# Latent attention on eight cores: a third buffer for doubled q and stacked k, two units weighted together, two tiles of probabilities added by VectorE

**Profile.** The page is one execution under the profiler, slowest core; times in us unless marked ns, Lnnn a source line. Parts: engine busy times, 40 slices in busy tenths (PEclk is TensorE's granted clock), DMA queues, the critical chain, the costliest instruction groups (busy, mean ns, idle before and its releaser), DMA issues. The chain is left out here.

```text
span 658.6 us, 6910 instructions; the slowest of 8 cores (653.2 to 658.6 us)
## 1 busy us (share of the span) xinstructions
PE 565.0 (86%) x2302; PEld 277.2 (42%) x2302; DVE 437.6 (66%) x814; ACT 280.4 (43%) x462; POOL 332.9 (51%) x158
## 2 busy tenths in 40 slices
PE   1757899798799879869987996999998997999885
PEld 0434453343354334324433542444334454544453
DVE  7658579679269647926973792664127768888475
ACT  2545444344334424533442443343443312788621
POOL 9300858759567846855785776676961200000000
PEclk9957999899989979998997999899997899999999
DMA  8092811820740271073017106200000000000000
GB/s 215 36 204 92 190 65 43 188 77 1 168 127 1 49 175 65 0 158 112 1 33 159 65 0 145 48 1 1 1 0 0 1 0 1 0 1 1 1 1 16
DMA packets 15957, 40.27 MB, mean 61 GB/s; under 512 B 3617, under 2 KB 6049, under 8 KB 15922
## 3 DMA queue, kind: packets, MB, share of 16 engines
q1 hardware_dynamic: 15922, 39.83, 24.2%
HBM read 6.20 MB, written 0.26 MB: 10 GB/s over the span
## 5 line engine op out<-in xcount | busy, mean ns | idle before, releaser
L575 POOL TENSOR_TENSOR prob_sum<-prob_sum,probs 128x1024 f32<-128x1024 f32 x92 | 245.2, 2666 | 85.8 <-ACT probs L649 79.7
L649 ACT ACTIVATE probs<-ps_s 128x512 f32<-128x512 f32 x256 | 146.5, 597 | 188.3 <-PE ps_s L829 185.2
L721 DVE TENSOR_REDUCE maxima<-ps_p 128x1 f32<-128x512 f32 x224 | 146.6, 683 | 117.8 <-PE ps_p L868 116.4
L837 PE MATMUL ps_o<-probs,v_tm 128*64 128x512 f32 x512 | 143.2, 639 | 0.0
L868 PE MATMUL ps_p<-k_hi_lo,q_hi_twice 128*128 128x512 f32 x224 | 101.4, 467 | 29.3 <-issue 22.9
L828 PE MATMUL ps_s<-q_hi_twice,k_hi_lo 128*128 128x512 f32 x256 | 115.8, 452 | 6.1 <-DMA q_lo_shift<-shift_fm 3.1
L829 PE MATMUL ps_s<-q_lo_shift,k_hi_one 128*128 128x512 f32 x256 | 104.4, 408 | 0.0
L828 PEld LDWEIGHTS ps_s<-q_hi_twice,k_hi_lo 128*128 128x128 f32 x256 | 50.7, 198 | 85.4 <-ACT probs L649 68.9
L868 PEld LDWEIGHTS ps_p<-k_hi_lo,q_hi_twice 128*128 128x128 f32 x224 | 43.0, 197 | 89.9 <-issue 67.3
L575 POOL TENSOR_TENSOR prob_sum<-probs 128x1024 f32<-128x1024 f32 x16 | 38.8, 2422 | 69.1 <-ACT probs L649 69.1
L1703 POOL TENSOR_TENSOR rest_fm<-h_fm_e,x_fm 128x256 f32<-128x256 f32 x2 | 1.4, 724 | 129.4 <-DVE h_fm_e L1732 129.4
(11 more groups left out here) (274 smaller groups left out, 637.0 us busy)
## 6 DMA issues: line engine op xcount, KB each, us to landing
swapped<-rot SPq DMA_DIRECT2D x30, 256.0 KB, 2.4
q_hi_twice<-swapped SPq DMA_DIRECT2D x28, 256.0 KB, 4.4
k_hi_lo<-rot SPq DMA_DIRECT2D x16, 256.0 KB, 5.9
q_lo_shift<-rot SPq DMA_DIRECT2D x16, 256.0 KB, 7.0
k_hi_lo<-swapped SPq DMA_DIRECT2D x14, 256.0 KB, 5.4
k_hi_one<-swapped SPq DMA_DIRECT2D x14, 256.0 KB, 7.4
q_hi_twice<-q_hi_twice SPq DMA_DIRECT2D x4, 256.0 KB, 4.1
x_tm<-in_x SPq DMA_DIRECT2D x2, 256.0 KB, 2.8
```

The lines of the kernel that those rows point to most:

```text
L575: pool.tensor_tensor(prob_sum[c][:], first[:], probs[u % 4][:], ALU.add).then_inc(added, 1)
L649: act.activation(probs[u % 4][:, h], ps_s[:, i % BANKS], ACT.Exp, scale=DH ** -0.5).then_inc(exp_done, 1)
L721: dve.tensor_reduce(maxima[:, c, j:j + 1], ps_p[:, bank], AX.X, ALU.max).then_inc(prep_read[bank], 1)
L837: last = pe.matmul(ps_o[own[h], :], t.v_tm[:, k], probs[u % 4][:, h], start=(k == 0), stop=(k == TT - 1))
```

**Timings so far.**

| what | value |
|---|---|
| time before, median of 3 runs | 660.51 us (659.76 to 662.27) |
| the profiled execution | 660.43 us, span 658.6 us on its slowest core |
| PE busy | 565.0 us (86%) |
| DVE busy | 437.6 us (66%) |
| POOL busy | 332.9 us (51%) |
| ACT busy | 280.4 us (43%) |
| mean granted TensorE clock of the slowest core | 0.936 |
| transpose of the maxima, third step after the first and seventh | 223.06 us and 451.3 us, so 57.1 us a step |
| DVE busy, 171.20:223.10 and 223.10:236.40 | 36.62 us of 51.9, 2.55 us of 13.3 |

**Task.**

```python
# x: (4, 1024, 128); H = 16 heads of DH = 64
h = layernorm(x) * ln_scale + ln_bias
q = (h @ w_down_q.T) @ w_up_q.T      # (b, H, s, DH)
k = (h @ w_down_kv.T) @ w_up_k.T
v = (h @ w_down_kv.T) @ w_up_v.T
q, k = rope(q), rope(k)
scores = q @ k.T / sqrt(DH)          # (b, H, s, s), s = 1024
out = (softmax(scores) @ v) @ w_out.T + x
```

**Change tried.** Doubled q and stacked k (`q_hi_twice`, `k_hi_lo`) get a third buffer, so that their copies no longer wait for the scores of the pair two before; the other copies still do. The value vectors are weighed for two units at once, at every odd unit. The maxima stand in four of five slots from slot 3 on. The last step of the maxima is a reduction in place of an elementwise maximum. Of the eight tiles of probabilities of a chunk, VectorE adds tiles 4 and 5 together into `pair_sum` (in the memory of `h_fm`), and GpSimd adds that sum, so that it makes 6 additions and not 7. Slots of the sums, the output, the rotation's low parts and the scaling move. A smaller scratch area for DMA makes room.

```diff
-            self.maxima = [0] * 6 + [1, 1, 1] + [1, 1, 2] * 2 + [1, 1, 1] + [1, 1, 0] * 6 + [1, 1, 2, 1, 1]
-            self.maxima += [0] * (3 * UNITS - len(self.maxima))
+            self.maxima = [0] * 3 + [1, 1, 1, 1, 0] * 7 + [1, 1, 1, 1] + [0] * 6
             self.turn, self.project = 42, {11: [(0, 0)], 12: [(0, 1)], 14: [(1, 0)], 15: [(1, 1)]}
-            self.vector = rope_at(n + 2, (18, 21, 24, 27, 30, 33), (43, 45))
+            self.vector = rope_at(n + 2, (18, 21, 24, 27, 30, 33), (36, 43))
             self.act = {4: [("take", n + 2, 0)], 5: [("take", n + 2, 1)], 9: [("hi", n + 2, 0)], 12: [("hi", n + 2, 1)]}
...
+            if 2 * n + i < 2 * PAIRS - 1 and n >= 0:
+                self.vector.setdefault(PAIR_AT[i], []).append(("pair_add", 2 * n + i))
...
+def added_with(k):
+
+    return k - (k >= PAIR_TILES[1])
...
-SUMS_AT, OUT_AT = (6, 29), (18, 39)
+ADDS, PAIR_TILES, PAIR_AT = 6, (4, 5), (19, 44)
+SUMS_AT, OUT_AT = (11, 35), (21, 46)
 LAST_SUMS_AT, LAST_OUT_AT = (6, 33), (18, 43)
 FIRST_LANE_AT = 47
 LAST_SUMMED = 3
-SCALE_AT = (3, 10)
+SCALE_AT = (4, 12)
...
+LAST_SCALE_AT = (3, 10)
 
 
 BANKS = 3
+AHEAD = 3
...
-    q_hi_twice = [[sb(f"q_hi_twice{p}{h}", [P, S], F32R) for h in range(2)] for p in range(2)]
-    k_hi_lo = [[sb(f"k_hi_lo{p}{h}", [P, S], F32R) for h in range(2)] for p in range(2)]
+    q_hi_twice = [[sb(f"q_hi_twice{p}{h}", [P, S], F32R) for h in range(2)] for p in range(AHEAD)]
+    k_hi_lo = [[sb(f"k_hi_lo{p}{h}", [P, S], F32R) for h in range(2)] for p in range(AHEAD)]
...
+    pair_sum = t.h_fm[:].rearrange("p (h q) -> p h q", h=2)
+    pair_added = sem("b_pair_added")
...
-            p = m % 2
+            p, wide = m % 2, m % AHEAD
...
             sp.wait_ge(hi_done, 2 * m + 1)
-            if m >= 2:
-                sp.wait_ge(qk_done, 2 * UNITS * (m - 1))
+            if m >= AHEAD:
+                sp.wait_ge(qk_done, 2 * UNITS * (m - AHEAD + 1))
             (q_hi, k_hi), (q_lo, k_lo) = ([x[:].bitcast(F32) for x in xs] for xs in (swapped if m else first_hi, rot))
             for h in range(2):
-                sp.dma_start(raw(q_hi_twice[p][h], own[h]), q_hi[own[h]]).then_inc(kept_placed[h], 16)
...
             sp.wait_ge(lo_done, 2 * (m + 1))
+            for h in range(2):
+                sp.dma_start(raw(k_hi_lo[wide][h], other[h]), k_lo[own[h]]).then_inc(lo_placed[h], 16)
             if m < 2:
                 sp.wait_ge(const_set, CONSTS)
-            for h in range(2):
-                sp.dma_start(raw(k_hi_lo[p][h], other[h]), k_lo[own[h]]).then_inc(lo_placed[h], 16)
+            else:
+                sp.wait_ge(qk_done, 2 * UNITS * (m - 1))
...
+                    if k == PAIR_TILES[0]:
+                        scales(n, u)
+                        continue
+                    if k == PAIR_TILES[1]:
+                        pool.wait_ge(pair_added, 2 * n + c + 1)
+                        second = pair_sum
+                    else:
+                        pool.wait_ge(exp_done, 2 * (UNITS * n + u + 1))
+                        second = probs[u % 4][:]
                     if k > 1:
-                        pool.wait_ge(added, 7 * (2 * n + c) + k - 1)
+                        pool.wait_ge(added, ADDS * (2 * n + c) + added_with(k) - 1)
...
-                    pool.tensor_tensor(prob_sum[c][:], first[:], probs[u % 4][:], ALU.add).then_inc(added, 1)
-                    for i in range(2):
-                        if n >= 1 - i and u == SCALE_AT[i]:
-                            scale(2 * n - 1 + i)
+                    pool.tensor_tensor(prob_sum[c][:], first[:], second, ALU.add).then_inc(added, 1)
+                    scales(n, u)
...
-                    act.wait_ge(added, 7 * (before // TT) + max(before % TT, 1))
+                    chunk, tile = divmod(before, TT)
+                    if tile in PAIR_TILES and chunk < 2 * PAIRS - 1:
+                        act.wait_ge(pair_added, chunk + 1)
+                    else:
+                        act.wait_ge(added, ADDS * chunk + added_with(max(tile, 1)))
...
-            dve.tensor_tensor(shift_tm[:], maxima[:, 0], maxima[:, 1], ALU.max).then_inc(max_done, 1)
+            dve.tensor_reduce(shift_tm[:], maxima[:].rearrange("p c j -> p j c"), AX.X, ALU.max).then_inc(max_done, 1)
+
+        def pair_add(chunk):
+            u = chunk * TT + PAIR_TILES[1]
+            dve.wait_ge(exp_done, 2 * (u + 1))
+            if chunk > 0:
+                dve.wait_ge(added, ADDS * (chunk - 1) + added_with(PAIR_TILES[1]))
+            dve.tensor_tensor(pair_sum, probs[(u - 1) % 4][:], probs[u % 4][:], ALU.add).then_inc(pair_added, 1)
...
-            pe.matmul(ps_s[:, bank], k_hi_lo[p][h][:, keys], q_hi_twice[p][h][:, q], start=True, stop=False)
+            pe.matmul(ps_s[:, bank], k_hi_lo[wide][h][:, keys], q_hi_twice[wide][h][:, q], start=True, stop=False)
...
-                if n >= 0 and u >= 2:
-                    weigh(n, u - 2)
-                elif n > 0:
-                    weigh(n - 1, UNITS - 2 + u)
+                if u % 2 and UNITS * n + u >= 3:
+                    for before in (3, 2):
+                        weigh(*divmod(UNITS * n + u - before, UNITS))
                 work_in(3 * u + 2)
```

More of the change, by code:

```diff
@@ L26 @@
 CORES = 8
+DMA_SCRATCH = 1024
 P = 128
@@ L190, in project_inputs @@
     n_tm = t.n_tm = sb("n_tm", [P, TT, D])
-    h_fm = sb("h_fm", [P, S])
+    h_fm = t.h_fm = sb("h_fm", [P, S])
     wd = sb("wd", [P, 2, P])
@@ L357, in __init__ @@
                 self.vector.setdefault(3 * (UNITS - TT + k) + 2, []).append(("add_late", k))
-        self.act, self.vector = ({k: [x for x in v if x[0] in ("normalise", "add_y", "add_late") or x[1] < PAIRS] for k, v in w.items()}
+        self.act, self.vector = ({k: [x for x in v if x[0] in ("normalise", "add_y", "add_late", "pair_add") or x[1] < PAIRS] for k, v in w.items()}
                                  for w in (self.act, self.vector))
@@ L489, in sync @@
         for m in range(PAIRS):
-            p = m % 2
+            p, wide = m % 2, m % AHEAD
             sp.wait_ge(hi_done, 2 * m + 1)
-            if m >= 2:
-                sp.wait_ge(qk_done, 2 * UNITS * (m - 1))
+            if m >= AHEAD:
+                sp.wait_ge(qk_done, 2 * UNITS * (m - AHEAD + 1))
             (q_hi, k_hi), (q_lo, k_lo) = ([x[:].bitcast(F32) for x in xs] for xs in (swapped if m else first_hi, rot))
             for h in range(2):
-                sp.dma_start(raw(q_hi_twice[p][h], own[h]), q_hi[own[h]]).then_inc(kept_placed[h], 16)
+                sp.dma_start(raw(q_hi_twice[wide][h], own[h]), q_hi[own[h]]).then_inc(kept_placed[h], 16)
             for h in range(2):
-                sp.dma_start(raw(q_hi_twice[p][h], other[h]), q_hi[own[h]]).then_inc(kept_placed[h], 16)
+                sp.dma_start(raw(q_hi_twice[wide][h], other[h]), q_hi[own[h]]).then_inc(kept_placed[h], 16)
             sp.wait_ge(hi_done, 2 * (m + 1))
@@ L504, in sync @@
                     sp.dma_start(k_halves[h][other[h]].bitcast(F32), k_hi[own[h], 0:QC]).then_inc(half_placed[h], 16)
-                sp.dma_start(raw(k_hi_lo[p][h], own[h]), k_hi[own[h]]).then_inc(kept_placed[h], 16)
+                sp.dma_start(raw(k_hi_lo[wide][h], own[h]), k_hi[own[h]]).then_inc(kept_placed[h], 16)
             sp.wait_ge(lo_done, 2 * (m + 1))
+            for h in range(2):
+                sp.dma_start(raw(k_hi_lo[wide][h], other[h]), k_lo[own[h]]).then_inc(lo_placed[h], 16)
             if m < 2:
                 sp.wait_ge(const_set, CONSTS)
-            for h in range(2):
-                sp.dma_start(raw(k_hi_lo[p][h], other[h]), k_lo[own[h]]).then_inc(lo_placed[h], 16)
+            else:
+                sp.wait_ge(qk_done, 2 * UNITS * (m - 1))
             for h in range(2):
@@ L560, in scale, with scales @@
             pool.tensor_tensor(o_norm[:], o_raw[:], recip[:], ALU.mult).then_inc(norm_done, 1)
+        def scales(n, u):
+            for i in range(2):
+                if n >= 1 - i and u == (LAST_SCALE_AT if n == PAIRS - 1 else SCALE_AT)[i]:
+                    scale(2 * n - 1 + i)
         for n in range(PAIRS):
@@ L567, in gpsimd @@
                     u = c * TT + k
-                    pool.wait_ge(exp_done, 2 * (UNITS * n + u + 1))
+                    if k == PAIR_TILES[0]:
[7 more added lines that the diff above has]
+                        second = probs[u % 4][:]
                     if k > 1:
-                        pool.wait_ge(added, 7 * (2 * n + c) + k - 1)
+                        pool.wait_ge(added, ADDS * (2 * n + c) + added_with(k) - 1)
                     elif n > 0:
@@ L766, in add_late @@
             dve.tensor_tensor(prob_sum[0][:], first[:], probs[u % 4][:], ALU.add).then_inc(late_added, 1)
-        parts = {"add_late": add_late, "sin": rope_sin, "cos": rope_cos, "add": rope_add, "lo": lo, "normalise": normalise, "add_y": add_y}
```

(11 more changed lines are left out.)

**Predicted.** The prediction took TensorE to bound the eight attention steps. Gains of about 65 us in idle time, clock, weighing and maxima, less 30 us of waits for VectorE, left about 35 us: 625 us, range 606 to 643.

**Effect.** The kernel now needs 2.0% more time.

The changed kernel takes 674.08 us (median of 4 runs, 672.88 to 675.61), the kernel before 660.32 us (4 runs, 659.76 to 662.27): a ratio of 1.0204, 95% interval 1.0171 to 1.0238. It is 13.8 us slower. A few executions ran with one die at a lower granted clock and took longer, and all times here are medians of the others. The profiled execution has a span of 673.8 us on its slowest core, at a mean granted clock of 0.924 (before: 658.6 us at 0.936).

What follows compares the result with a forecast made beforehand.

Steps and rivals of the forecast that it cites:

- the third buffer lets those copies leave in mid-step: At each attention step's start: copies of doubled q and stacked k leave mid-step, removing most of 22.9 us TensorE idle time.
- the 22.9 us of idle time: TensorE's idle time ahead of the next pair's first maxima, waiting for doubled q and stacked k; most of it should go.
- the 15 to 20 us of clock: After each such wait TensorE's granted clock was 0.50 for at least 5.6 us; six or seven of these cost 15 to 20 us.
- the 65 us: Whole expected gain in attention: idle time, slow clock, weighing in twos and the wait for the elementwise maximum, together about 65 us.
- the weighing, put at 18 us: TensorE weighing two units together: some 60 fewer changes between scores and weighing and back, about 0.3 us each, 18 us saved.
- the last step of the maxima: TensorE's wait of 1.67 us for the elementwise maximum should mostly go in six steps, 8 us saved.
- the 30 us set against them: Slots 18 to 36: VectorE needs some 26 us, TensorE alone about 19; TensorE waits 5 us in each of six steps.
- 3.5 us at seven boundaries: How the idle time ahead of the maxima was spread: about 3.5 us at each of seven boundaries between steps.
- some 2.8 us a step for the slow clock: TensorE after the wait at a step's start: granted clock 0.50 for at least 5.6 us, costing some 2.8 us.
- The prediction's way to the other side: VectorE, slowed by sharing memory with GpSimd, paces the whole step and lowers TensorE's clock: 668 us; slower by over 0.5%: 0.04.

**Why the prediction was wrong.**

The prediction was 625 us, 606 to 643, with 93% for faster; the kernel went from 660.3 to 674.1 us.

**The main cause.** The change gives the copies of doubled q and stacked k a third buffer, but leaves them where they were in SyncE's queue: behind the write of the previous pair's shift row (its maxima, turned into a row of `q_lo_shift`), which waits for the turned maxima near the end of the step. So they don't leave in mid-step but 2.14 us after the turn (TensorE's transpose of the maxima), and the next pair's first maximum can't start until 12.5 us after it. That is why the kernel didn't get faster. It got slower mainly because the same change starts the maxima at slot 3 and not at slot 6, and so moves three slots of scores and weighing from ahead of that moment to behind it. TensorE's idle time ahead of the maxima rose from 22.9 to 39.4 us, with the slow clock that follows. Three runs show it. With the copies alone moved ahead of the shift row the kernel took 632.5 us, 41.5 us less. With the maxima alone put back to slot 6 it took 661.8 us, 12.3 us less. With two buffers in place of three it took 672.5 us, and the copies left 2.14 us after the turn as well: where the queue stands, the third buffer is worth nothing.

**The step that failed: "the third buffer lets those copies leave in mid-step".** It carried the 22.9 us of idle time and the 15 to 20 us of clock, most of the 65 us. The prediction read one wait, that for the scores of two pairs before, from the diff, and not the one behind it in the same queue. The trace of before had it: issuing the shift row took SyncE from 223.68 to 225.10 us, the step's last scores were done at about 225.9 us, and the first of the copies was issued at 226.01 us. The two waits ended 0.8 us apart, so taking away the later one could bring 0.8 us a step at most; with the weighing of two units together the last scores end 1.7 us after the turn and not 2.9, and nothing is left for the buffer.

**The sizes behind that step.** With the order changed as well, the kernel gains 27.6 us on the one before, and its 632.5 us lie in the predicted range. That is partly luck, as the terms around it were off both ways: the weighing, put at 18 us, brought nothing, the last step of the maxima 3 us and not 8, and VectorE cost less than the 30 us set against them. The idle time was spread wrongly too: in the trace of before it isn't 3.5 us at seven boundaries but 3.5 to 5.1 us at five, and under 1.5 us in each of the first two steps.

**The clock.** The prediction took some 2.8 us a step for the slow clock after the wait. It is the upper end of what was measured. In the changed kernel the 5.60 us behind a wait of 6.53 us ran at a mean granted clock of 0.70, which is some 1.7 us lost, and matmuls at the start of it follow each other 0.43 us apart (306.02, 306.45, 306.87 us) and not 0.23 (311.89, 312.12, 312.34 us). With the wait gone, what lies behind the first maximum got shorter by 1.0 to 2.9 us a step, 10.6 us in five. The Trainium skill, "TensorE: Matmul & The Clock Gate", section "Wait — 56ns, not 53.3ns?", gives 426.7 and 215.7 ns from start to start for 512 columns at 1.2 and 2.4 GHz. The trace agrees with it, with about 0.01 us more at the faster one.

**Weighing two units together, 18 us.** A block of eight weighing matmuls takes 1.94 us, two blocks of four 1.08 us each, and the change of kind between scores and weighing costs what was read. But the saving shows only in slots where TensorE waits for nobody. Weighed one at a time, the changed kernel took 670.2 us against 674.1 us, and the one with the copies ahead 632.8 us against 632.5 us: a term of nought. With the copies ahead it gained 1.1 us a step in five steps and lost 5.3 us in the first two; in the changed kernel the five steps gained nothing, as TensorE waited for the copies all the same, and the 5.3 us were lost too. It was wrong to add the whole of it to waits that would take it up, all the more as the prediction itself said that VectorE holds TensorE between slots 18 and 36.

**VectorE, 30 us given back.** The mechanism was right, and its stretch nearly so. From the first part of the rotation at slot 18 to the end of the low part at slot 36 (324.79 to 347.86 us) VectorE was busy without a break, 23.1 us against the forecast of 26, and TensorE for 20.0 us against 19. The pair addition takes 1.21 us, not 2. TensorE's direct waits for reduced maxima rose from 5.8 to 21.6 us, about half of the 30 us, and without the additions alone the kernel took 665.1 us, 8.9 us less, with 8.8 us less of that wait. So the additions are the second cause of the slowdown. They don't show that VectorE was the main one: with the copies ahead the wait for it was the same 21.6 us, and the kernel was 41.5 us faster. The prediction's way to the other side, 668 us with VectorE setting the pace of the whole step, had the direction and a part of the cause, not the main one; that its figure lies near the 674.1 us is luck.

**The last step of the maxima, 8 us.** The reduction in place of the elementwise maximum fell from a mean of 1.76 to 0.18 us, but TensorE's wait ahead of the turn only from 9.5 to 6.4 us: 3 us in place of 8. Of the 1.22 us that are left in the step shown, 0.8 us pass before VectorE is through with the reductions ahead of it (at 292.49 us).

**What the parts don't settle.** The maxima's start (12.3 us), the pair additions (8.9 us) and the weighing (3.9 us, hardly clear of its interval) add up to more than 13.8 us, as they overlap and other parts gained. From the first turn of the maxima to the last the changed kernel takes 14.0 us more. Of these, 6.5 lie in the first two steps, whose maxima weren't moved, and with one unit weighed at a time 5.3 of the 6.5 are gone. In the second step the wait of 1.18 us ahead of the first maxima became 5.04 us, the granted clock of the stretch behind it fell from 1.00 to 0.90, and TensorE's waits for reduced maxima rose from 1.6 to 5.9 us (2.6 us with one unit at a time). Why the larger blocks do so there wasn't tried.

**What to carry to other kernels.**

A copy leaves when the last wait ahead of it in its queue ends. Before another buffer is put in to let a transfer start early, read from the queue's own timeline what was issued just before it: if that is a write that waits for the end of the stage, the buffer buys nothing until the order is changed as well. And work that fills a wait for a transfer is free where it stands; moving the consumer of the transfer to an earlier slot turns that work into time behind the wait, and here behind such a wait the granted clock was low as well. A saving on one engine is counted only in the slots where no other engine and no transfer holds it.

**What the runs showed of the hardware.**

A maximum of 128x16 elements took VectorE 1.76 us on average as an elementwise operation, and 0.18 us as a reduction of 128x32. In the trace of before, with VectorE above and GpSimd below:

```profile
220.96 2.05 DVE L753 TENSOR_TENSOR shift_tm<-maxima 128x16 f32<-128x16 f32 x1
```

```profile
214.59 8.38 POOL L575 TENSOR_TENSOR prob_sum<-prob_sum,probs 128x1024 f32<-128x1024 f32 x3
```

The small operation ends at 223.01 us, right as GpSimd's additions end (222.97 us), and so it is in all seven steps: 0.94 to 2.05 us, each ending within 0.05 us behind an addition of GpSimd. In the changed kernel GpSimd stood still at each of the seven reductions, so that trace alone doesn't tell whether the reduction waits less or had nothing to wait for. The kernel without the pair additions tells: there GpSimd was adding at six of the seven, and they took 0.19 us all the same:

```profile
231.44 0.19 DVE L770 TENSOR_REDUCE shift_tm<-maxima 128x16 f32<-128x32 f32 x1 [0.20 <-DVE maxima L738]
```

```profile
230.62 2.34 POOL L593 TENSOR_TENSOR prob_sum<-prob_sum,probs 128x1024 f32<-128x1024 f32 x1
```

The Trainium skill, "SBUF — State Buffer", section "Who interferes with whom", says that a VectorE instruction with two SBUF inputs contends with a GpSimd instruction that reads SBUF, and that one with a single input, outside the modes that use both ports, does not. This case agrees, with 0.94 to 2.05 us for the one and 0.19 us for the other while GpSimd was adding.

The copies of 256 KB that fill the buffers of q and k landed 4.4 to 7.4 us after their issue in the kernel before (medians), and in the two steps shown the first maximum started 10.4 us after the first of them was issued. So copies issued just behind the turn come too late for a consumer a few slots further on.
